# Gathered rows added by VectorE in two of four steps, four-deep buffers, and a copy moved to ScalarE, in a graph network kernel

### Which function is being tuned?

```
# L0: degree-normalised convolution
h    = X * rsqrt(clip(deg_out, 1))
agg  = segment_sum(h[src], dst) * rsqrt(clip(deg_in, 1))
g    = relu(agg @ W) + relu(X @ Wres)         # then batch norm, residual, layer norm
# L1: two layers of messages
h = x @ W_enc.T + b_enc
for l in range(2):
    m   = relu(concat(h[src], h[dst]) @ msg_W1[l].T + msg_b1[l])
    m   = m @ msg_W2[l].T + msg_b2[l]
    agg = segment_sum(m, dst)
    h   = layer_norm(h + concat(h, agg) @ upd_W[l].T + upd_b[l])
```

### What was edited?

- In a layer's batch, the p rows of steps 2 and 3 are no longer added by an identity product on TensorE. VectorE reads the q part from PSUM, adds the gathered rows from the ring, and writes `msg`; ScalarE then applies relu to `msg` in place. Steps 0 and 1 go as before. The additions for batch i-1 stand between the chain operations of an earlier batch.
- `turned`, `msg`, `onehot` and the PSUM tiles are four deep instead of three, the second product runs three batches behind instead of two, and the degrees stage has four PSUM accumulators instead of two.
- A layer's first batch waits for the first of the eight q chunks and not for all eight.
- In conv, the copy of x out of PSUM goes from VectorE to ScalarE.

```
-HR, QR, BEHIND = 3, 3, 2
+HR, QR, BEHIND = 4, 4, 3
+DA = 2
...
-    AR = 2 if degrees else QR
+    AR = 4 if degrees else QR
...
                     for c in range(RC):
-                        sp.dma_start(q_ring[...], chunk(table_q, turn_back(c))).then_inc(s_q[0], 16)
-                    sp.wait_ge(s_q[0], 16 * RC)
-                sp.sem_inc(s_n, 1)
+                        sp.dma_start(q_ring[...], chunk(table_q, turn_back(c))).then_inc(s_q[0] if c else s_q_first, 16)
+                    sp.wait_ge(s_q_first, 16)
+                    sp.sem_inc(s_n, 1)
+                    sp.wait_ge(s_q[0], 16 * (RC - 1))
+                sp.sem_inc(s_n, RC if degrees else RC - 1)
...
-                        pool.wait_ge(s_seg if degrees else s_pq, third(ends, k))
+                        pool.wait_ge(s_seg if degrees else s_add, third(ends, k))
...
+                def picked(i):
+                    if i % 8 == 0:
+                        slots[1] = load(mybir.EngineType.DVE, m.picks[0:1, i:i + 8])
+                    rows = [ring[:, bass.ds(slots[1][i % 8] // (1 << (7 + 6 * j)) % 64 * W, F)] for j in range(4 - DA, 4)]
+                    for at in rows:
+                        nc.vector.lower_ap(at)
+                    return rows
+
+                def add(i, rows, k):
+                    j, b = 4 - DA + k, i % QR
+                    if k == 0:
+                        dve.wait_ge(s_pq, i + 1)
+                        if i >= QR:
+                            dve.wait_ge(s_seg, i - QR + 1)
+                    last = nc.vector.tensor_tensor(msg[:, b, j * P:(j + 1) * P], ps_m[:, b, j * P:(j + 1) * P], rows[k], ALU.add)
+                    if k == DA - 1:
+                        last.then_inc(s_add, 1)
+
-                def chain(i):
+                def chain(i, between=None):
...
                     for j in range(4):
+                        if between:
+                            between(j)
                         s = 4 * i + j
...
+                    rows = picked(i - 1) if 1 <= i <= NB else None
+
+                    def between(j):
+                        if rows and j < DA:
+                            add(i - 1, rows, j)
                     if i >= lag:
-                        chain(i - lag)
+                        chain(i - lag, between)
...
-                        act.wait_ge(s_pq, i + 1)
+                        act.wait_ge(s_add, i + 1)
                         if i >= QR:
                             act.wait_ge(s_seg, i - QR + 1)
-                        nc.scalar.activation(msg[:, i % QR, :], ps_m[:, i % QR, :], ACT.Relu).then_inc(s_msg, 1)
+                        nc.scalar.activation(msg[:, i % QR, 0:(4 - DA) * P], ps_m[:, i % QR, 0:(4 - DA) * P], ACT.Relu)
+                        added = msg[:, i % QR, (4 - DA) * P:CH]
+                        nc.scalar.activation(added, added, ACT.Relu).then_inc(s_msg, 1)
...
-                        nc.tensor.matmul(to, m.ident[:], rows[j], start=True, stop=False)
-                        last = nc.tensor.matmul(to, turned[...], slots[j], start=False, stop=True)
+                        if j < 4 - DA:
+                            nc.tensor.matmul(to, m.ident[:], rows[j], start=True, stop=False)
+                        last = nc.tensor.matmul(to, turned[...], slots[j], start=j >= 4 - DA, stop=True)
...
-                    if i >= 2:
-                        pe.wait_ge(s_chain, 4 * i - 4)
+                    if i >= AR:
+                        pe.wait_ge(s_chain, 4 * (i - AR + 1))
...
# conv
-                pipelined(dve, [(scale, 0), (copy_x, 0), (add, 2), (stats, 2)])
+                pipelined(dve, [(scale, 0), (add, 2), (stats, 2)])
...
+                    nc.scalar.copy(x_t[:, b % 2, :], ps_x[:, b % 2, :]).then_inc(s_x_t, 1)
...
-                pipelined(act, [(copy_agg, 0), (relu, 1)])
+                pipelined(act, [(copy_x, 0), (copy_agg, 0), (relu, 1)])
```

More of the change, by code:

```diff
@@ L620, in _ @@
                 nc.vector.memset(m.slots[:], 0)
+                nc.vector.memset(m.picks[:], 0)
                 nc.vector.memset(ends[:], 1)
@@ L676, in _ @@
                 nc.vector.tensor_scalar(ik(7), ik(4), 1, None, ALU.add)
-                link(nc.vector.tensor_scalar(ik(6), ik(5), 1 - RC, 0, ALU.add, ALU.max))
-                link(nc.vector.tensor_scalar(ik(8), ik(6), 1, None, ALU.add))
+                link(nc.vector.tensor_scalar(ik(8), ik(5), 1, None, ALU.add))
                 of = lambda k, j: ik(k).rearrange("o (b j) -> o b j", j=4)[:, :, j]
@@ L689, in _ @@
                 nc.vector.tensor_copy(m.slots[:, 0:NB], table[:, :, 1])
+                nc.vector.tensor_copy(m.picks[:, 0:NB], table[:, :, 0])
                 link(nc.vector.tensor_scalar(tf[:, 2, :], sen_row[0:1, 1:1 + TP].rearrange("o (c j) -> o c j", j=4)[:, :, 3], 1.0, None, ALU.add))
@@ L784, in edge_stage @@
         s_turned, s_pq, s_msg, s_hot, s_seg, s_gap = (sem(n) for n in ("s_turned", "s_pq", "s_msg", "s_hot", "s_seg", "s_gap"))
-        s_d = [sem(f"s_d{r}") for r in range(DR)]
-        s_out, s_q, s_go = [sem("s_out0"), sem("s_out1")], [sem("s_q0"), sem("s_q1")], sem("s_go")
+        s_d, s_add = [sem(f"s_d{r}") for r in range(DR)], sem("s_add")
+        s_out, s_q, s_go, s_q_first = [sem("s_out0"), sem("s_out1")], [sem("s_q0"), sem("s_q1")], sem("s_go"), sem("s_q_first")
         load = lambda eng, at: nc.values_load_multi_w_load_instructions(
@@ L796, in _ @@
                     for c in range(RC):
-                        sp.dma_start(q_ring[:, c * CH:(c + 1) * CH], chunk(table_q, turn_back(c))).then_inc(s_q[0], 16)
-                    sp.wait_ge(s_q[0], 16 * RC)
-                sp.sem_inc(s_n, 1)
+                        sp.dma_start(q_ring[:, c * CH:(c + 1) * CH], chunk(table_q, turn_back(c))).then_inc(s_q[0] if c else s_q_first, 16)
+                    sp.wait_ge(s_q_first, 16)
+                    sp.sem_inc(s_n, 1)
+                    sp.wait_ge(s_q[0], 16 * (RC - 1))
+                sp.sem_inc(s_n, RC if degrees else RC - 1)
                 def landed(c):
@@ L803, in landed @@
                     if not degrees and c + RC < NCHUNK:
-                        sp.wait_ge(s_q[c % 2], 16 * (c // 2 + 1) + (16 * RC if c % 2 == 0 else 0))
+                        sp.wait_ge(s_q[c % 2], 16 * (c // 2 + 1) + (16 * (RC - 1) if c % 2 == 0 else 0))
                     sp.sem_inc(s_n, 1)
@@ L880, in _ @@
                         hot(i)
+                    if degrees:
+                        if i >= lag:
+                            chain(i - lag)
+                        continue
+                    rows = picked(i - 1) if 1 <= i <= NB else None
+                    def between(j):
+                        if rows and j < DA:
+                            add(i - 1, rows, j)
                     if i >= lag:
-                        chain(i - lag)
+                        chain(i - lag, between)
+                    else:
+                        for j in range(DA):
+                            between(j)
                 if degrees:
-                    dve.wait_ge(s_n, 1 + NCHUNK)
+                    dve.wait_ge(s_n, RC + NCHUNK)
                     nc.vector.tensor_scalar(m.norm[:, 1, :], m.deg[:, 1, :], 1.0, None, ALU.max).then_inc(s_root, 1)
@@ L957, in combine @@
                     landed = due(i)
-                    rows, slots = addressed([row(i, j) for j in range(4)]), addressed([slot(i, j) for j in range(4)])
+                    rows, slots = addressed([row(i, j) for j in range(4 - DA)]), addressed([slot(i, j) for j in range(4)])
                     pe.wait_ge(s_turned, 2 * i + 2)
@@ L963, in combine @@
                         to = ps_m[:, i % QR, j * P:(j + 1) * P]
-                        nc.tensor.matmul(to, m.ident[:], rows[j], start=True, stop=False)
-                        last = nc.tensor.matmul(to, turned[:, i % QR, j * P:(j + 1) * P], slots[j], start=False, stop=True)
+                        if j < 4 - DA:
+                            nc.tensor.matmul(to, m.ident[:], rows[j], start=True, stop=False)
+                        last = nc.tensor.matmul(to, turned[:, i % QR, j * P:(j + 1) * P], slots[j], start=j >= 4 - DA, stop=True)
                     last.then_inc(s_pq, 1)
@@ L988, in sum_rows @@
                     for j in range(4):
-                        last = nc.tensor.matmul(ps_a[:, i % 2, where(j):where(j) + F], onehot[:, i % HR, j, :], rows[j], start=True, stop=True)
+                        last = nc.tensor.matmul(ps_a[:, i % AR, where(j):where(j) + F], onehot[:, i % HR, j, :], rows[j], start=True, stop=True)
                     last.then_inc(s_seg, 1)
@@ L1082, in scale @@
                                             m.norm[:, 1, bass.ds(c * J, J)].unsqueeze(2).to_broadcast([P, J, D]), ALU.mult).then_inc(s_agg, 1)
[L1084 to L1088, removed]
                 def add(c, b, turn):
@@ L1106, in stats, with copy_x @@
                     last.then_inc(s_stat, 1)
```

(8 more changed lines are left out.)

### What does the profiler show before the change?

One profiled execution on the slowest core, in us unless ns is written; L12 is line 12 of the kernel. 1 busy time (PEld: TensorE's weight loads), 2 busy tenths in 40 slices (PEclk: granted clock), 3 DMA queues, 4 the chain that ended last, 5 costly groups with the idle time before them and its releaser, 6 DMA issues. The chain is left out here.

```text
span 4117.6 us, 93572 instructions
## 1 busy us (share of the span) xinstructions
PE 3228.9 (78%) x25704; PEld 2898.0 (70%) x25704; DVE 2743.7 (67%) x8734; ACT 2372.1 (58%) x5642; POOL 1717.2 (42%) x1684
## 2 busy tenths in 40 slices
PE   5966436555469989974999878999849998889998
PEld 3733225444345569974988877999849988879998
DVE  9999646554468888862666555666516665458888
ACT  3789515544434458862666544666526665447888
POOL 0000335556600023335445553655464555526553
PEclk9999867766689999996999998999969999899999
DMA  0057314333248879983555432899826554318887
GB/s 18 2 171 226 124 40 108 92 92 83 68 131 281 278 272 393 383 328 95 190 176 182 146 120 79 305 328 328 305 84 190 190 170 154 121 58 254 262 261 221
DMA packets 446861, 752.22 MB, mean 183 GB/s; under 512 B 112153, under 2 KB 114329, under 8 KB 446569
## 3 DMA queue, kind: packets, MB, share of 16 engines
q1 hardware_dynamic: 365800, 568.42, 41.9%
q0 software_dynamic: 37632, 77.15, 7.1%
q10 hardware_dynamic: 43136, 102.98, 7.1%
HBM read 438.91 MB, written 309.19 MB: 182 GB/s over the span
## 5 line engine op out<-in xcount | busy, mean ns | idle before, releaser
L874 DVE SCALAR_TENSOR_TENSOR edges_acc<-edges_acc,keep,edges_ps_a 128x128 f32 (+1 forms) x2352 | 820.2, 349 | 426.7 <-remote 169.3
L842 POOL DMA_INDIRECT ring<-table_p,esrc x784 | 761.1, 971 | 647.1 <-PE edges_ps_m L965 355.8
L964 PE MATMUL edges_ps_m<-ring,ident 128*128 x3136 | 646.0, 288 | 145.2 <-issue 111.9
L965 PE MATMUL edges_ps_m<-edges_q_ring,edges_turned 128*128 x3136 | 633.2, 283 | 40.0 <-issue 39.1
L859 DVE TENSOR_TENSOR edges_onehot<-iota,drel 128x512 f32<-128x512 f16 x441 | 303.4, 689 | 524.4 <-DMA table_p<-nodes_p_out 321.0
L932 ACT ACTIVATE edges_msg<-edges_ps_m 128x512 f32<-128x512 f32 x392 | 231.5, 591 | 684.5 <-PE edges_ps_m L965 229.5
L964 PEld LDWEIGHTS edges_ps_m<-ring,ident 128*128 128x128 f32 x3136 | 498.3, 199 | 168.7 <-issue 129.2
L989 PE MATMUL edges_ps_a<-ring,edges_onehot 128*128 x1568 | 322.3, 370 | 291.4 <-DVE edges_acc L874 181.2
L965 PEld LDWEIGHTS edges_ps_m<-edges_q_ring,edges_turned 128*128 128x128 f32 x3136 | 499.4, 200 | 45.1 <-issue 43.9
L974 PE MATMUL edges_ps_a<-edges_onehot,edges_msg 128*128 128x128 f32 x3136 | 438.2, 285 | 105.5 <-issue 101.7
L989 PEld LDWEIGHTS edges_ps_a<-ring,edges_onehot 128*128 128x128 f32 x1568 | 280.7, 269 | 332.8 <-issue 304.0
(11 more groups left out here) (312 smaller groups left out, 7046.5 us busy)
## 6 DMA issues: line engine op xcount, KB each, us to landing
table_z<-nodes_z_t SPq DMA_DIRECT2D x196, 256.0 KB, 5.0
table_p<-nodes_p_out SPq DMA_DIRECT2D x196, 256.0 KB, 4.1
table_q<-nodes_q_out ACTq DMA_DIRECT2D x196, 256.0 KB
edges_q_ring<-table_q SPq DMA_DIRECT2D x196, 256.0 KB
edges_d_ring<-table_d ACTq DMA_DIRECT2D x98, 512.0 KB
table_t<-edges_acc SPq DMA_DIRECT2D x196, 256.0 KB
nodes_in_a<-table_t SPq DMA_DIRECT2D x196, 256.0 KB
nodes_in_z<-table_z SPq DMA_DIRECT2D x196, 256.0 KB, 4.2
```

The lines of the kernel that those rows point to most:

```text
L842: nc.gpsimd.indirect_dma_start(out=ring[:, e % RE * W:e % RE * W + P], out_offset=None, in_=table[:, :], in_offset=bass.IndirectOffsetOnAx ...
L874: nc.vector.scalar_tensor_tensor(out=to, in0=to, scalar=m.keep[:, s:s + 1], in1=ps_a[:, i % AR, where(j):where(j) + F], op0=ALU.mult, op1= ...
L964: nc.tensor.matmul(to, m.ident[:], rows[j], start=True, stop=False)
L965: last = nc.tensor.matmul(to, turned[:, i % QR, j * P:(j + 1) * P], slots[j], start=False, stop=True)
```

### How long did it take before?

| what | value |
|---|---|
| time, median of 3 | 4121.63 us (4117.42 to 4126.93) |
| profiled execution: time | 4119.3 us |
| its span | 4117.6 us |
| busy TensorE (matmul) | 3228.9 us, 78% |
| busy VectorE | 2743.7 us, 67% |
| busy ScalarE | 2372.1 us, 58% |
| busy GpSimd | 1717.2 us, 42% |
| mean DMA rate | 183 GB/s |
| granted TensorE clock, mean | 0.905 of full |

### Faster or slower?

The edit cost 1.8% of the run time.

The changed kernel takes 4196.69 us (median of 8, 4189.01 to 4207.21) against 4123.6 us for the kernel before (median of 8 as well): a ratio of 1.0178, 95% interval 1.0166 to 1.0189, slower by 73 us where 100 us less was forecast. The profiled execution took 4189.92 us, its span 4188.2 us.

What follows compares the result with a forecast made beforehand. TensorE bounds the layers' early edge stages, then VectorE after the change; gathers bound them later. Layers 60, degrees 45 and conv 8 us sum to 113, discounted to 100: 4020 us predicted, range 3930 to 4095.

Steps and rivals of the forecast that it cites:

- 0.3 us less: Layers' early edge stage: a batch falls from about 3.07 to 2.75 us; on some 100 batches, 30 us per layer.
- the early start: Layers' edge stages: starting after the first q chunk saves a few us more; both layers together 60 us.
- VectorE's pace: Layers' edge stage: 2.1 us a batch plus two additions makes 2.6 us, near 2.75 with hand-offs, so VectorE becomes the limit.
- the additions would cost 0.2 to 0.3 us each: VectorE in the layers: each 128-wide addition, standing between dependent chain operations, can fill their latency.
- gathers would set the pace late in the stage: Layers' edge stage, later part: gathers limit, GpSimd busy 30.15 of 50 us, TensorE 37.74; little gain expected there.
- Degrees: Degrees stage: four PSUM buffers remove TensorE's round trip to VectorE's chain while work is plentiful; 45 us saved.
- conv: Conv stage: moving the copy off VectorE gives at most 4%, about 8 us, since TensorE is busy 211.01 of 220.
- The way named to the other side: Layers: additions at 0.35 us, ScalarE waiting for VectorE, lower TensorE clock; 3.3 us a batch, 4150 us; slower given 0.11.

### Why was the prediction wrong?

The change made the kernel slower by 1.8%, mainly because it made the release of the gather ring wait for VectorE. GpSimd may overwrite a group of ring tiles only after the last reader; with the additions, that reader is VectorE, whose second addition ends 4.9 us (median) after the batch's products, and 9.2 us or more in a tenth of the batches. Two kernels that differ in this release alone show what it costs: with VectorE adding a constant tile in place of the gathered rows, the kernel took 1.008 of the time before with the release by VectorE and 0.976 with the release by TensorE's products. ScalarE waited for VectorE in both, so that wait is not what cost these 3.2%. With VectorE's address work kept as well, and the release by TensorE, the kernel took 0.988 of the time before instead of 1.018, and an edge stage 733 us instead of 788; VectorE read its rows from another table there, so this second comparison changes two things.

How a late release costs is shown in part. The rows are not late: a batch's group of tiles had been announced 11 to 13 groups ahead through most of the stage. But the gathers, which GpSimd issues in groups of four, then come in tighter bunches (after the first 16 groups, 182 us of a layer's stage have at least five gathers in the 7 us behind, against 104 before), and in these TensorE at times issues only one product record per 0.7 or 1.4 us. This slow issue took 115 us of a layer after the change, 18 before, and 4 with the gathers left out. The number of gathers alone does not settle it: with four in the 7 us behind, TensorE was slow for a quarter of the time after the change and for 0.01 of it before. What goes with it more closely is a group of four gathers that starts within 1 us of the end of the group before: 25 of 82 groups in layer 0 after the change (115 us), 9 before (18 us), 32 with the constant tile (141 us), 19 with the constant tile and the release by TensorE (74 us). TensorE's clock falls with slow issue: it was at the lower of its two levels (1.2 GHz) for 257 us of layer 0 in 27 stretches, against 129 us in 10. Why bunched gathers slow TensorE's issue stays open. The loading of instructions does not explain it: its DMA packets were under way for 8 of the 127 us that the slow steps of layer 0 last (the 115 us and their usual time), about their share of the whole stage (59 of 790 us).

Point by point:

- The step that failed is "0.3 us less" a batch, 3.07 to 2.75 us, which with the early start made 60 us in all. It compared VectorE's undisturbed pace with TensorE's disturbed mean. Without the gathers TensorE's twelve products take 2.68 us a batch, so the 3.07 held 0.4 us of disturbance. VectorE's pace was 2.73 us, close to the forecast, but 2.94 us on average with the register loads, which were not in the sum; and disturbance comes on top of it too: with the gathers and the late release a batch took 3.42 us, with the release by TensorE 3.1 us. So there was no gain to be had: with the gathers left out of both, the changed kernel's edge stage is 48 us longer (661 against 612 us), and with the release given back to TensorE it is 3 to 4 us longer than before (with the rows from another table): 733 and 734 against 729 and 732 us.
- The sum had no term for the release. The move of that signal from TensorE to VectorE was in the diff and was not weighed; it is the 3.2% above.
- That the additions would cost 0.2 to 0.3 us each between chain operations was right: 288 ns each. Their address work was not in the sum: with a constant tile added, and so without it, the usual batch is 0.34 us shorter. Taken away alone it brought only 1.0% (1.018 to 1.008), and slow issue grew from 115 to 141 us a layer; with the release by TensorE as well, the kernel took 0.976.
- That gathers would set the pace late in the stage is not what the trace before shows: GpSimd was busy there, but from 2300 to 2560 us TensorE waited only 1.5 us for landed rows, and about 36 us of its idle time were put down to its own issue.
- The early start after one q chunk gave nothing: the first chain ends 92 us into the stage, before 90 to 93. The first products started 3 us earlier.
- Degrees gave 34 us for 45, conv 12 us for 8. Those terms were sound. With the additions alone undone the kernel took 0.983, degrees 36 us and conv 13 us less than before, and the two edge stages 9 and 11 us less; as the early start gave nothing, that came with the deeper buffers.
- The way named to the other side put the loss down to dearer additions (0.35 us each with address work), ScalarE's wait for VectorE and a lower clock: 3.3 us a batch, 4150 us. The longer batch and the lower clock came, at 3.42 us and 4197 us. But the main cause was another: the release alone, with VectorE's additions and ScalarE's wait kept, was worth 3.2%. Nor did the clock fall for want of products: with the two products that were taken out of each batch done again, the kernel took 1.026.

The Trainium skill, page "TensorE: Matmul & The Clock Gate", section "A second HAM failure mode: psum-queue depth-cycling", tells of a kernel whose TensorE often idled briefly between groups of products and whose clock then went back and forth. The trace agrees as far as the clock goes, with 27 low-clock stretches in a stage where there were 10; here the idle stretches of slow issue lie inside the groups.

### What carries over to other kernels?

When work moves from one engine to another, look at every signal that moves with it: a buffer's release that now waits for a later engine can cost more than the work saves, even where the buffer's data lie ready far ahead. Compare paces of the same kind: take the floor of the engine that is to become the limit, with its register loads and address work, against the floor of the one that is the limit now, and add the same disturbance to both. Where a prefetch runs far ahead, its own traffic is worth a run without it.

### What did the hardware show that was not expected?

- Gathers issued by GpSimd slow TensorE's issue inside product groups, with no semaphore between: in the changed kernel for 0.03 of the time or less with one to three gathers in the 7 us behind, about half of it with five and over 0.7 of it with six, and beside each of the 25 groups in layer 0 that followed the one before within 1 us. With the gathers left out the kernel before took 0.949 of its time, its two edge stages 116 and 119 us less.
- A register load on VectorE (eight words) takes 0.60 us (median) and an address operation about 0.2 us. They hide while VectorE has idle time, and stand on the path once it sets the pace: in the two layers 118 us of idle time at 100 loads after, 21 us at 50 before. The Trainium skill, page "Runtime: NRT & Kernel Launch", section "Instruction fetch mechanics", puts a register load, which that page describes as one from HBM, at about 200 ns a register even in bulk; the eight words here come from a tile on the chip, and together they took the time of three such.
